# Node terms turned by TensorE and written as whole rows; self-loop scores sent tile by tile

**Profiler page.** How to read it: one execution, slowest core, us unless ns; L and a number is a source line. 1 busy time by engine, 2 the same in 40 slices (tenths; PEclk the granted TensorE clock), 3 DMA queues, 4 the chain that set the end, 5 groups by cost and what they waited for, 6 DMA issues and landing times. The chain is left out here.

```text
span 2651.8 us, 35107 instructions
## 1 busy us (share of the span) xinstructions
PE 2177.5 (82%) x11137; PEld 1788.3 (67%) x11138; DVE 1611.2 (61%) x2575; ACT 611.7 (23%) x1237; POOL 768.4 (29%) x761
## 2 busy tenths in 40 slices
PE   5989945888888870067859999999979999996988
PEld 4167735777777770056748888888868878775876
DVE  7699957999999910288755334432246663354257
ACT  0055532222222200033221112210022111224421
POOL 1588813777777767300010000000000000000000
PEclk9999977999999955578879999999989999998999
DMA  1344443222222140544065435632256654431246
GB/s 49 99 131 152 133 13 116 57 61 55 59 57 57 49 164 2 203 177 166 28 218 189 146 121 198 223 146 95 95 207 231 240 200 159 175 124 56 88 179 212
DMA packets 127524, 339.99 MB, mean 128 GB/s; under 512 B 39578, under 2 KB 47437, under 8 KB 126001
## 3 DMA queue, kind: packets, MB, share of 16 engines
q1 hardware_dynamic: 92529, 282.99, 31.5%
q0 software_dynamic: 33440, 52.83, 6.7%
q10 hardware_dynamic: 1440, 2.62, 0.3%
HBM read 231.96 MB, written 106.22 MB: 128 GB/s over the span
## 5 line engine op out<-in xcount | busy, mean ns | idle before, releaser
L1696 PE MATMUL ch_acc<-ch_right_hi_a,ch_left_hi 128*128 128x512 f32 x1520 | 603.4, 397 | 26.9 <-issue 23.7
L1699 PE MATMUL ch_acc<-ch_right_lo_a,ch_left_hi 128*128 128x512 f32 x1520 | 598.0, 393 | 0.0
L784 POOL DMA_INDIRECT s_tab<-sc_score,sc_pair_i x444 | 480.7, 1083 | 188.5 <-issue 134.4
L1696 PEld LDWEIGHTS ch_acc<-ch_right_hi_a,ch_left_hi 128*128 128x128 f32 x1520 | 288.6, 190 | 88.8 <-issue 29.7
L1699 PEld LDWEIGHTS ch_acc<-ch_right_lo_a,ch_left_hi 128*128 128x128 f32 x1520 | 288.5, 190 | 62.0
L1698 PE MATMUL ch_acc<-ch_right_hi_a,ch_left_lo 128*128 128x512 f32 x820 | 321.4, 392 | 0.0
L856 PE MATMUL sc_msgs<-sc_xlr_hi,sc_hot_t 128*128 x888 | 231.9, 299 | 63.7 <-issue 34.3
L297 POOL DMA_INDIRECT edge_tab<-pr_record,pr_slot_i x160 | 202.8, 1267 | 127.1 <-issue 127.1
L804 ACT ACTIVATE sc_hot_w<-sc_hot,sc_weight 128x128 f32<-128x128 f32 x444 | 142.0, 390 | 376.3 <-DVE sc_hot L950 376.3
L856 PEld LDWEIGHTS sc_msgs<-sc_xlr_hi,sc_hot_t 128*128 128x128 f32 x888 | 169.2, 191 | 82.4 <-issue 82.4
L1159 PE MATMUL so_turn<-so_ident,so_prob 128*128 128x128 f32 x400 | 65.2, 336 | 191.5 <-ACT so_prob L1126 137.7
(11 more groups left out here) (279 smaller groups left out, 3578.5 us busy)
## 6 DMA issues: line engine op xcount, KB each, us to landing
sc_rows<-row_tab SPq DMA_DIRECT2D x111, 256.0 KB, 3.3
s_tab<-pr_empty SPq DMA_DIRECT2D x10, 2560.0 KB
so_scores<-s_tab SPq DMA_DIRECT2D x10, 2560.0 KB, 10.7
ch_left_in<-adj_tab SPq DMA_DIRECT2D x40, 640.0 KB, 5.0
x<-ch_y SPq DMA_DIRECT2D x30, 512.0 KB, 3.0
ch_left_in<-x SPq DMA_DIRECT2D x30, 512.0 KB, 4.2
ch_row_in<-x SPq DMA_DIRECT2D x30, 512.0 KB, 5.6
z<-ch_y SPq DMA_DIRECT2D x20, 512.0 KB, 2.6
```

What stands on the lines that cost most here:

```text
L784: eng.indirect_dma_start(s_tab, bass.IndirectOffsetOnAxis(ap=pair_i[:, c:c + 1], axis=0), score[:, c * HEADS:(c + 1) * HEADS], None).then_ ...
L1696: eng.matmul(here, high, right_hi(n)[:, n0:n0 + 512], start=(k == 0), stop=False, skip_group_check=True)
L1699: mm = eng.matmul(here, high, right_lo(n)[:, n0:n0 + 512], start=False, stop=(k == kt - 1), skip_group_check=True)
```

**Starting point.**

| | before |
|---|---|
| median of 3 runs | 2655.69 us (2654.68 to 2657.39) |
| profiled execution | 2653.63 us, span 2651.8 us |
| PE busy | 2177.5 us (82%) |
| DVE busy | 1611.2 us (61%) |
| POOL busy | 768.4 us (29%) |
| ACT busy | 611.7 us (23%) |
| preparing ends, scores begin | about 397 us from the span's start |
| softmax reads `lin_tab` | issued at 1093.1 us, landed 14.9 us later |

**Reference program.**

```python
x = x * jax.lax.rsqrt(ms + EPS) * rms_w
x = x @ W_down                                   # 1250 x 256
loop = jnp.arange(n, dtype=edge_index.dtype)
src = jnp.concatenate([edge_index[0], loop])
dst = jnp.concatenate([edge_index[1], loop])
xl = (x @ Wl).reshape(n, H, D)
xr = (x @ Wr).reshape(n, H, D)
msg = xl[src] + xr[dst]
act = jnp.where(msg > 0, msg, NEG_SLOPE * msg)   # NEG_SLOPE = 0.2
e = jnp.einsum('ehd,hd->eh', act, att)
...                                              # softmax of e over the edges of each dst
out = jax.ops.segment_sum(alpha[..., None] * xl[src], dst, num_segments=n)
return out.reshape(n, HID) @ W_up
```

**Change tried.**

`lin` is kept by heads, then tiles. When its last tile is done, TensorE transposes the 128 x 40 block into PSUM, ScalarE copies it to `lin_t` (40 rows of 128), and one transfer writes 40 rows of 512 bytes in place of four transfers of single numbers. Each `e_self` transfer waits for its own tile, in place of all of them. `lin_tab` holds the same as before.

```diff
-        lin = sb("lin", [P, NT, HEADS], F32)
+        lin = sb("lin", [P, HEADS, NT], F32)
+        lin_t = sb("lin_t", [HEADS * NT, P], F32)
...
 (sync engine)
-            eng.wait_ge(self_ready, NT)
             eng.wait_ge(empty_out, 16 * NT)
             flat = s_tab.rearrange("r h -> (r h)")
             for t in range(NT):
                 first = t * P * (NPAD + 1) * HEADS
                 cells = flat[first:first + P * (NPAD + 1) * HEADS]
+                eng.wait_ge(self_ready, t + 1)
                 eng.dma_start(cells.rearrange("(p w) -> p w", p=P)[:, 0:HEADS], e_self[:, t, :]).then_inc(last_out, 16)
-            eng.wait_ge(lin_ready, NT)
-            for h in range(HEADS):
-                eng.dma_start(lin_tab[h, :].rearrange("(t p) -> p t", p=P), lin[:, :, h],
-                              allow_slow_non_contiguous=True).then_inc(last_out, 16)
-            eng.wait_ge(last_out, 16 + 16 * HEADS + 16 * NT)
+            eng.wait_ge(lin_left, 1)
+            eng.dma_start(lin_tab.rearrange("h (t p) -> (h t) p", p=P), lin_t[:, :]).then_inc(last_out, 16)
+            eng.wait_ge(last_out, 32 + 16 * NT)
...
 (ScalarE, behind the three copies to routed)
+            eng.wait_ge(lin_turned, 1)
+            eng.activation(lin_t[:, :], tp[0:HEADS * NT, 0:P], ACT.Copy).then_inc(lin_left, 1)
...
 (TensorE, behind the last tile)
+            eng.wait_ge(lin_ready, NT)
+            eng.transpose(tp[0:HEADS * NT, 0:P], lin[:, :, :].rearrange("p h t -> p (h t)"), ident[:, :]).then_inc(lin_turned, 1)
...
 (VectorE, leave)
-                eng.tensor_reduce(lin[:, i, :], prod_l[:, :].rearrange("p (h d) -> p h d", h=HEADS), AX.X, ALU.add)\
+                eng.tensor_reduce(lin[:, :, i], prod_l[:, :].rearrange("p (h d) -> p h d", h=HEADS), AX.X, ALU.add)\
                    .then_inc(lin_ready, 1)
```

More of the change, by code:

```diff
@@ L198, in prepare_phase @@
         lin_ready = sem("pr_lin_ready")
+        lin_turned = sem("pr_lin_turned")
+        lin_left = sem("pr_lin_left")
         tabs_out = [sem(f"pr_tabs_out{k}") for k in range(2)]
```

**Outcome.** Run time went down by 0.89%.

| | before | after |
|---|---|---|
| median of 20 runs | 2655.36 us (2649.01 to 2662.76) | 2625.72 us (2619.74 to 2652.07) |
| ratio of the runs | | 0.9911, 95% interval 0.9894 to 0.9928 |
| profiled execution | 2653.63 us, span 2651.8 us | 2646.95 us, span 2645.2 us |
| preparing ends, scores begin | 397.02 us | 368.04 us |

The medians lie 29.6 us apart. The ratio says 23.6 us, with an interval of 19.1 to 28.1 (a ratio's distance from 1, times 2655.36), since it goes by all runs: 15 of the 20 executions after took 2619.7 to 2634.2 us, and five took 2646.0 to 2652.1. The profiled execution is one of those five, so its own time must not be read as the gain.

The account below looks back on a forecast made before the run. The prediction took the end of preparing to be bound by one transfer group of 5120 tiny writes; the next phase begins at about 371.0 in place of 397.0, so 2655.7 - 26 = 2629.7; predicted 2629.5 us, range 2623 to 2638.

Parts of the forecast that it names:

- these transfers alone hold the barrier: End of preparing: four node-term transfers, issued behind ten self-loop transfers until 372.46 us, are waited for another 23.3 us.
- The new path: End of preparing: last reduction at 365.0 us, transpose and copy until 366.6, issue about 0.6, landing 2.0 to 3.0: 369.8.
- The landing of a 256 KB write: End of preparing: the write of xlr_tab, taken as measure for the new node-term transfer's landing, 2.0 to 3.0 us.
- feared slow tail of the self-loop writes: End of preparing: small self-loop writes may land slowly too, leaving about 8 us of the wait, for a time of 2637.
- 5120 tiny writes: End of preparing: the four node-term transfers, 5 KB each in 4-byte numbers, take their time from 5120 tiny writes.
- all of it does: Whole kernel: phases are serial behind barriers, so the next phase's 26 us earlier start reaches the end in full.
- strongest way to the other side: Long chain of PE products: clock 2% lower over 1320 us costs 26 us, time 2656 or 2662; chance of slower 0.02.

**Why the prediction was right, and where a term of it was off.**

**The main cause: crowded single-number writes.** Before the change the end of preparing waited 23.3 us for four transfers of single 4-byte numbers, 5120 writes packed into a table of 20 KB; as 40 rows of 512 bytes in one transfer that wait is 1.0 us. The next phase begins at 368.04 us in place of 397.02, and the median falls from 2655.36 to 2625.72 us. The forecast was 2629.5 us (its sum gives 2629.7) with a range of 2623 to 2638, faster with a chance of 0.95.

**What set the end.** The forecast said that these transfers alone hold the barrier, and that the issues count for a few us. Right: with the node terms turned and the self-loops left as they were, the next phase began at 372.32 us, 24.7 us earlier than before; with the self-loops alone sent tile by tile it began at 395.47 us, and the time was within its interval of no change (ratio 0.9985, 0.9958 to 1.0013). The two halves are not a plain sum. While the crowded writes are there, the earlier issues bring 1.5 us, and once they are gone the earlier issues bring 4.3 us (372.32 - 368.04).

**The new path was sized too long.** The forecast gave 1.6 us from the last node term to the end of the copy, 0.6 us to the issue and 2.0 to 3.0 us to the landing, so 4.8 us for the path and a gain of 26 us in all. It was 0.83 us (364.55 to 365.38), 0.31 us and a wait of 1.0 us, 2.2 us for the path, and the next phase began 29.0 us earlier. Some 0.45 us of these 29.0 are not the change's, since preparing itself came earlier in that execution. The landing of a 256 KB write, 2.0 us, was a poor stand-in for one of 20 KB. The feared slow tail of the self-loop writes (8 us) isn't there: the last of them was issued at 364.89 us, and everything had landed by about 366.7 us (the last issue ends at 365.72, and the wait behind it is 1.0 us).

**Why the wait was long was only half right.** The forecast put it down to 5120 tiny writes, by their number. With the same 5120 numbers written 512 bytes apart, the time from the first issue to the release was 7.8 us in place of 25.8, so about 18 of 25.8 us came from the writes lying close together, and only the rest from there being so many transfers and writes. With 2560 close writes of 8 bytes it was 8.9 us. The wrong half didn't harm the sum, since the change removes both and the 23.3 us of waiting were read from the trace, not worked out from a price for each write.

**Does it reach the end?** The forecast said all of it does, since phases are serial. In the usual execution so it is: in a second profile of the change the scores phase took 695.7 us, as before, and the medians differ by 29.6 and, in another series of runs, by 29.8 us (2658.13 and 2628.34). But five of the first 20 executions, and one of six later ones, lay some 20 us higher, and the first profile shows why for one of them: in the scores phase GpSimd's scatters took 2.09 and 1.55 us in turn for most of 100 us, 57 of them where the other profile has 73, and the phase took 717.4 us. The forecast didn't foresee this; it is why the ratio over all runs, 0.9911, is nearer 24 than 29 us, and the median shows the whole gain only because such executions are fewer than half. That the change causes it is not shown. The phase is the same code, and starts the same way; what makes one execution fall into the bad stretch was not tried. A few runs of the kernel before also lay over 20 us above their median (2683.32, 2687.65 and 2680.23 us), but they have no profile. That makes 3 such executions of 50 before and 6 of 26 with the change, too few to say whether the change makes them more frequent.

**The granted clock.** The forecast's strongest way to the other side was a granted clock 2% lower in the long chain of products. It didn't come: over the last 1320 us of the span the clock was 0.97 before and in both profiles after, and the span behind the scores took 1559.1, 1559.8 and 1565.1 us. The 6 us of the last are not explained.

**What to carry to other kernels.**

A small table that is written just ahead of a barrier deserves a look at its landing and not at its bytes: 20 KB in single numbers cost 23.3 us of waiting, and 1.0 us in rows. Turning the block is not the point; rows of 160 bytes, as the data lay, landed as fast (1.1 us) without transpose and copy, so where the reader can take another order, the transfer alone is enough. Take the gain from phase starts in the trace and from many runs, since one execution can hide 22 of 29 us in another phase.

**What the runs showed of the hardware.**

Single 4-byte writes are slow by nearness more than by number: 5120 of them took 25.8 us into 20 KB and 7.8 us with 512 bytes between neighbours, each from the first issue to the release. In the packed case 7.1 us of this came after the last packet had ended, in the other 2.4 us, and behind 40 rows of 512 bytes 0.3 us, so the packets alone don't tell when a write has landed.

GpSimd's scatters keep in step with the loop of VectorE. While VectorE worked without pause they took 0.96, 0.96 and 1.42 us, or 2.09 and 1.55 us, in each repeat of 4.25 us; with VectorE idle, 40 of them took 37.88 us, 0.95 us each (first profile after, busy us and count of GpSimd):

```profile
968.00:1018.00 50.00, 37.88 (x40) 0.50 0.03 2
```

The Trainium skill, page "SBUF — State Buffer", section "SBUF: two separate sides", says that GpSimd cannot write the descriptors of its transfers while VectorE holds the port that the two share. The trace agrees in that some scatters are longer beside a busy VectorE (1.42 to 2.09 us in place of 0.95). A busy TensorE alone does not make them longer: from 920 to 948 us of the same profile TensorE was busy throughout, VectorE and ScalarE not at all, and the scatters took 0.96 to 0.97 us. ScalarE was idle in both of these stretches, so that VectorE alone does it is not shown; nor is which of its operations would.
